# Input blocks laid out contiguously, expert pairs interleaved with the combine, and TensorE's warming calls moved, in a two-layer vision transformer

## The chip, the cores and the metric

The kernel runs on the 8 cores of one Trainium2 chip. Each core computes 4 of the 32 images on its own; no data passes between cores. The metric is the device time in microseconds of the slowest core. Engines of a core are named as in the profile: PE is TensorE (matmuls), PEld its weight loads, DVE VectorE, ACT ScalarE, POOL GpSimd, SP the engine that issues the DMAs.

## The reference

```python
h = tok(x, W, b, cls_token, pos_embedding)            # 37 tokens of 256 per image
h = layernorm(h + attn0(h, q, k, v, output_proj))     # 16 heads of 16, causal
h = layernorm(h + moe(h, Wr, We))                     # 8 experts 256x256, top 2, capacity 14
h = layernorm(h + attn1(h, w_q, w_k, w_v, w_o))       # 16 heads of 64, causal
h = layernorm(h + ffn(h, w_gate, w_up, w_down))       # quantised: relu(g)^2 * u, width 1024

def moe(x, Wr, We):        # shapes cut
    top_vals, top_idx = top_k(x @ Wr.T, 2);  w = softmax(top_vals)
    pos = running count of earlier (token, choice) pairs of the image for the same expert
    keep = pos < C         # C = int(37 * 2 / 8 * 1.5) + 1 = 14
    expert_in[e, pos] = x  # for the kept ones
    expert_out = expert_in[e] @ We[e]
    return sum_k w[k] * expert_out[top_idx[k], pos]
```

The feed-forward layer quantises its input rows to 8 bits (127 / largest magnitude of the row), its weights to -1, 0, 1 (by the mean magnitude of the matrix), and its hidden rows to 8 bits again.

## The kernel before

A core's 4 images are two pairs, g = 0 and 1. The tokens of a pair stand on 101 partitions (image a at partition 64 a, 37 tokens). Nearly every stage is written once for each pair, so that one pair's work on DVE and ACT lies beside the other's on PE. There is no tile framework: each engine has its own list of instructions, written out by hand at the end of its block (PE from `warm_up()`, ACT from `keep_q0()`, DVE from the memsets), and an engine takes its list in that order. Semaphores join the lists: `full[kind]` says that PE has filled a bank of PSUM, `drained[kind]` that it was copied out, `..._ready` that a tile in SBUF is there. Which of the eight banks a stage fills stands in the table `FILLINGS`, and `claim` waits until the bank's last holder was drained.

**Loads.** SP issues all loads at the start, in one queue: four chunks of the input with the token weights (`xw`, line 365; 128 partitions by 6 blocks of 148 tokens and 256 weight columns), the constants (line 366: identity, mask, position embedding, class token, token bias, router weights and tables), the two halves of the first layer's q and k weights (line 369), and then the other weights in order of use.

**Start.** PE runs 72 small matmuls (`warm_up`), then `embed` (24 PE instructions for the tokens), some warming matmuls, then `project0` for k and q. The embedding's result is copied by DVE in `keep_h0t` (line 997), which adds the positions; ahead of it on DVE stand the wait for the constants, the adds of bias and class token to the positions (lines 1273 and 1274) and three casts (1275 to 1277). ACT and PE wait for these casts by `tables_ready`.

**Warming calls.** `keep_warm(n, bank)` issues n matmuls of 128 x 128 by 512 columns of ones into a bank that is filled anew afterwards. It has no use but to keep PE busy. It stands ahead of `project0` (6), of the first pair's flips of h1, h2 and of the quantised x (`WARM_NORM`, 6 each), ahead of the places of the routing (4), on both sides of `xr_flip(1)` (2 each), and about the flips of the hidden rows. A flip is a transpose on PE.

**Routing and experts.** `h1_flip`, `route` (logits), `residual_moe`, then `places` counts earlier tokens by a matmul with a triangle, DVE turns this into one-hot slots (line 1129), `dispatch` gathers rows into the experts' slots by matmuls (the copies out of PSUM are `keep_xs` on ACT and DVE), `experts(g)` multiplies pair g's slots by the 8 experts' weights in two halves u of 4 experts, `spread_flip` flips the gates, and `combine(g)` adds the gated outputs to the residual. The outputs are copied by `keep_ys`, pair 0 on ACT and pair 1 on DVE (line 1083). DVE then takes each pair's layer norm (`norm1_front`, `norm1_back`, with the square root on POOL, line 1369), `h2_flip(g)` flips the result, and `values1` is the first matmul of the second layer: it needs the rounded halves h2t_hi (ACT) and h2t_lo (DVE, line 1072). `sum_sizes(0)` sums the magnitudes of the gate weights for their scale; DVE takes it up in `ternary_mean(0)` and `ternary_inverse(0)`, ahead of h2t_lo in its list.

**Feed-forward.** `xr_flip(g)` flips the quantised rows, `keep_xqt` (DVE, line 1189) copies them, `gate_up(g, u)` multiplies, ACT and DVE form the hidden rows (`relu_gate`, `square_gate`, `hidden`), and `down(g)` ends it. `keep_h3(g)` on ACT makes the residual for the last sum; `keep_h3(1)` stands ahead of the last copy `keep_hqt(1, 0)`.

Of the kernel before, what the change touches and what calls it, by code (L numbers as in the profile page):

```python
# [16 lines left out]
CORES, PAIRS = 8, 2  # L17
PER_SIDE = SIDE // PATCH
S = PER_SIDE * PER_SIDE + 1
# [3 lines left out]
GT = SLOT * (IMG - 1) + S  # L23
# [21 lines left out]
WARM_Q = 6  # L45
WARM_NORM = 6
WARM_ROUTE = 4
# [11 lines left out]
C_HALF = C_BEFORE + GT  # L59
C_IOTA = C_HALF + 2  # L60
C_PLACE = C_IOTA + E
C_POS = C_PLACE + CAP
C_CLS = C_POS + KD * S
C_TOKB = C_CLS + KD
C_WR = C_TOKB + KD
C_ALL = C_WR + KD * E

# [21 lines left out]
def vit_tower(nc, consts, xw, qk0w, v0w, o0w, we, qk1w, v1w, o1w, wg, wu, wd, out):  # L89
    ctx = ExitStack()  # L90
    with ctx:
        def sb(name, shape, dt=F32):
            return ctx.enter_context(nc.sbuf_tensor(name, shape, dt))
# [12 lines left out]
        half_of = cst[:, C_HALF:C_HALF + 2]  # L106
        iota = cst[0:GT, C_IOTA:C_IOTA + E]
        place_of = cst[0:GT, C_PLACE:C_PLACE + CAP]
        pos_t = cst[:, C_POS:C_POS + KD * S].rearrange("p (k s) -> p k s", k=KD)
        cls_t = cst[:, C_CLS:C_CLS + KD]  # L110
        tokb_t = cst[:, C_TOKB:C_TOKB + KD]
# [14 lines left out]
        space_xw = sb("space_xw", [128, KP * (T + D)])  # L126
        xw_t = space_xw[:, :].rearrange("p (k n) -> p k n", k=KP)
        x_in, tokw_t = xw_t[:, :, 0:T], xw_t[:, :, T:T + D]
        q1 = space_xw[:, 0:8 * T].rearrange("p (k t) -> p k t", k=8)
        k1 = space_xw[:, 8 * T:16 * T].rearrange("p (k t) -> p k t", k=8)  # L130
# [257 lines left out]
        def _(pe):  # L388
# [190 lines left out]
            def experts(g):  # L579

                ps = claim(pe, "ye", g)
                if g == 0:
                    pe.wait_ge(drained["xs"], 2)
                for u in range(2):
                    for k in range(KD):
                        for z in range(4):
                            e = 4 * u + z
                            if g == 0:
                                pe.wait_ge(w_in[f"we{e // 2}"], 16)
                            last = mm(ps[PLACES * z:PLACES * z + PLACES, u * D:(u + 1) * D], xs[:, g, k, e, :],  # L590
                                      we_t[:, e // 2, k, e % 2 * D:(e % 2 + 1) * D], k == 0, k == KD - 1)
                last.then_inc(full["ye"], 1)
# [185 lines left out]
            keep_warm(2, banks[6])  # L778
            xr_flip(1)
            keep_warm(2, banks[6])  # L780
# [13 lines left out]
        def _(act):  # L794
# [184 lines left out]
            keep_h3(0)  # L979
            relu_gate(1, 0)  # L980
# [8 lines left out]
            keep_h3(1)  # L989
            keep_hqt(1, 0)  # L990
        @block.vector
        def _(dve):
# [87 lines left out]

            def keep_ys():
                dve.wait_ge(full["ye"], 2)
                nc.vector.tensor_copy(ys[1][:, :, :], bank_of("ye", 1).rearrange("p (u d) -> p u d", u=2)).then_inc(ys_ready[1], 1)
# [187 lines left out]
            dve.wait_ge(w_in["const"], 16)  # L1271
# [33 lines left out]
            keep_ys()  # L1305
# [194 lines left out]
```

## Time and profile before

| | us |
|---|---|
| time, median of 3 runs | 97.07 (97.01 to 97.55) |
| the profiled execution's time | 96.94 |
| its span, first to last instruction (core 0, the slowest) | 95.0 |
| spans of the eight cores | 92.4 to 95.0 |
| PE busy, of core 0's span | 79.2 (83%), 937 instructions |
| DVE, ACT, POOL busy | 51.4, 43.2, 12.5 |
| share of PE in the chain that ended last | 59% (DVE 16%, DMA 8%, issue 6%, ACT 5%) |

### The profile page before, as it was taken

The numbers are of one execution on the slowest core, as the hardware profiler recorded it, in microseconds if no ns is written. First come the engines' busy times: TensorE is split into PE (matmuls) and PEld (weight loads), VectorE is DVE, ScalarE is ACT, GpSimd is POOL, SyncE is SP. The second block draws the span as 40 slices with busy tenths as digits, with TensorE's granted clock in tenths as the row PEclk, the third lists the DMA queues.
The fourth block names the chain that finished last, engine by engine and source line by source line (L and its number), as shares of the span: only waits on it lengthen the run. The fifth ranks groups of instructions, "written<-read, shape, count | busy, mean of one in ns | idle before, by whom it ended". The sixth has DMA issues, their size and how long they took to land.

```text
span 95.0 us, 2315 instructions; the slowest of 8 cores (92.4 to 95.0 us)
## 1 busy us (share of the span) xinstructions
PE 79.2 (83%) x937; PEld 60.7 (64%) x937; DVE 51.4 (54%) x140; ACT 43.2 (45%) x79; POOL 12.5 (13%) x38
## 2 busy tenths in 40 slices
PE   5989999699959769989599999899979729999700
PEld 5968589499536544556279899777968405447500
DVE  1000547855645359024816257288858683998761
ACT  6000010823324051255667849866880156899300
POOL 7920000000220000002200000000000069000040
PEclk9999999999997555599999999999999999999999
DMA  2989999999999999500000000000000000000003
GB/s 25 278 191 299 340 319 359 295 286 333 299 281 319 355 423 414 214 17 0 0 0 0 10 0 7 0 0 7 0 7 0 0 0 0 0 0 0 0 0 114
DMA packets 3690, 12.33 MB, mean 130 GB/s; under 512 B 352, under 2 KB 1504, under 8 KB 3040
## 3 DMA queue, kind: packets, MB, share of 16 engines
q1 hardware_dynamic: 3680, 12.19, 40.0%
q8 instruction: 7, 0.11, 0.5%
q14 instruction: 3, 0.02, 0.1%
HBM read 11.92 MB, written 0.26 MB: 128 GB/s over the span
## 4 chain that ended last, share of the span: by engine, by line
PE 59%; DVE 16%; DMA 8%; issue 6%; ACT 5%; SPq 2%; POOL 1%; POOLq 1%; DVEq 0%; ACTq 0%
PE psum L390 53%; DMA cst<-in_consts 8%; PE psum L400 3%; PE psum L495 3%; SPq L365 2%; DVE stats L1041 2%; DVE p L1015 2%; DVE nmax L1013 2%; POOL rstd L1369 1%; DVE h L1056 1%; DVE var_eps L1051 1%; ACT space_xw L796 1%; DVE stats L1159 1%; DVE mv L1044 1%; ACT p L811 1%
## 5 line engine op out<-in xcount | busy, mean ns | idle before, releaser
L1369 POOL TENSOR_TENSOR rstd<-var_eps,mhalf 101x1 f32<-101x1 f32 x8 | 4.6, 571 | 72.9 <-DVE var_eps L1051 53.0
L390 PE MATMUL psum<-ones_b 128*128 128x512 bf16 x44 | 12.0, 401 | 0.0
L390 PE MATMUL psum<-h2t,space_qk 128*128 128x148 f32 x64 | 8.5, 289 | 0.0
L390 PEld LDWEIGHTS psum<-h2t,space_qk 128*128 128x128 f32 x64 | 8.3, 188 | 0.1
L881 ACT ACTIVATE ff_raw<-ff_raw,magic_t,winv 128x1024 f32<-128x1024 f32 x6 | 7.3, 1237 | 0.5 <-DVE winv L1245 0.4
L390 PEld LDWEIGHTS psum<-ones_b 128*128 128x128 bf16 x44 | 4.4, 102 | 3.8 <-issue 0.5
L390 PE MATMUL psum<-we_raw,xs 128*32 128x256 f32 x64 | 6.1, 563 | 0.8 <-issue 0.8
L390 PE MATMUL psum<-space_xw 64*37 64x37 f32 (+1 forms) x152 | 5.7, 218 | 1.0 <-DMA space_xw<-in_xw 0.5
L1013 DVE TENSOR_REDUCE nmax<-psum 101x16 f32<-101x592 f32 x4 | 3.1, 772 | 6.0 <-PE psum L390 6.0
L875 ACT ACTIVATE wq<-ff_raw 128x1024 bf16<-128x1024 f32 x6 | 6.3, 1051 | 0.0
L390 PEld LDWEIGHTS psum<-space_xw 64*37 64x37 f32 (+1 forms) x152 | 4.9, 127 | 2.1 <-ACT space_xw L796 1.1
L796 ACT ACTIVATE q<-psum 128x296 f32<-128x296 f32 x1 | 0.4, 417 | 11.3 <-PE psum L390 11.3
L390 PEld LDWEIGHTS psum<-we_raw,xs 128*32 128x32 f32 x64 | 3.1, 160 | 3.6 <-issue 3.2
L390 PE MATMUL psum<-o1t,space_vo 128*128 128x148 f32 x32 | 4.5, 293 | 0.6 <-DVE o1t L1087 0.6
L390 PE MATMUL psum<-ones_b,few_ones 128*32 128x64 bf16 x72 | 4.0, 241 | 1.1 <-DVE ones_b L1262 1.1
L811 ACT ACTIVATE p<-p 101x592 f32<-101x592 f32 x4 | 2.8, 712 | 4.5 <-DVE p L1015 4.5
L390 PEld LDWEIGHTS psum<-o1t,space_vo 128*128 128x128 f32 x32 | 4.1, 188 | 0.7 <-DVE o1t L1087 0.7
L390 PEld LDWEIGHTS psum<-ones_b,few_ones 128*32 128x32 bf16 x72 | 3.9, 128 | 1.1 <-DVE ones_b L1262 1.1
L495 PE MATMUL psum<-cst,p 101*101 101x101 f32 x32 | 3.8, 261 | 0.9 <-ACT p L811 0.9
L1273 DVE TENSOR_SCALAR cst<-cst 128x36 f32<-128x36 f32 x2 | 0.5, 238 | 7.4 <-DMA cst<-in_consts 7.4
L390 PE MATMUL psum<-wq,xqt 128*101 128x512 bf16 x16 | 3.8, 380 | 0.6 <-issue 0.5
L390 PE MATMUL psum<-v1w_hi,h2t_hi 128*101 128x512 f32 x8 | 3.3, 418 | 1.2 <-DVE h2t_lo L1072 1.2
(170 smaller groups left out, 160.4 us busy)
## 6 DMA issues: line engine op xcount, KB each, us to landing
we_raw<-in_we SPq DMA_DIRECT2D x4, 512.0 KB, 12.6
space_qk<-in_qk1w SPq DMA_DIRECT2D x2, 1024.0 KB, 22.5
space_vo<-in_v1w SPq DMA_DIRECT2D x1, 1024.0 KB, 10.0
ff_raw<-in_wg SPq DMA_DIRECT2D x1, 1024.0 KB, 15.9
ff_raw<-in_wu SPq DMA_DIRECT2D x1, 1024.0 KB, 22.5
ff_raw<-in_wd SPq DMA_DIRECT2D x1, 1024.0 KB, 25.7
space_vo<-in_o1w SPq DMA_DIRECT2D x1, 1024.0 KB, 25.8
space_xw<-in_xw SPq DMA_DIRECT2D x2, 404.0 KB, 5.1
```

The costliest lines, as they stand in the source:

```text
L365: sp.dma_start(xw_t[:, c, :], xw[:, c, :]).then_inc(w_in[f"xw{i}"], 16)
L390: return nc.tensor.matmul(o, l, r, start=first, stop=last)
L400: last = nc.tensor.transpose(ps[0:size, i * step:i * step + GT], src[:, i * size:(i + 1) * size], (ident if id_ is None else id_)[0:GT, 0:GT])
L495: last = nc.tensor.transpose(banks[BANKS_OF[kind, b][m // 4]][0:GT, m % 4 * GT:(m % 4 + 1) * GT], pairs_of[:, m, 0:GT], ident[0:GT, 0:GT])
L796: return nc.scalar.activation(o, i, ACT.Copy, scale=scale)
L811: nc.scalar.activation(p[b][:, :, 0:S], p[b][:, :, 0:S], ACT.Exp).then_inc(p_exp[layer], 1)
L875: nc.scalar.activation(wq[:, i, c], ff_raw[i][:, c], ACT.Abs, accum_out=wabs[:, 2 * i + half:2 * i + half + 1]).then_inc(wabs_ready, 1)
L881: nc.scalar.activation(x, x, ACT.Identity, scale=winv[:, i:i + 1], bias=magic_t[:, :]).then_inc(wround, 1)
L1013: nc.vector.tensor_reduce(nmax[b][:, :, :], half_banks(f"s{layer}", b), AX.X, ALU.max, negate=True).then_inc(nmax_ready[layer], 1)
L1015: nc.vector.tensor_tensor(score_rows(b), half_banks(f"s{layer}", b), nmax[b][:, :, :].unsqueeze(3).to_broadcast([GT, 2, 8, S]), ALU.add).t ...
L1041: nc.vector.bn_stats(stats[g][:, i, :], src).then_inc(ln_stats, 1)
L1369: nc.gpsimd.tensor_tensor(rstd[g][:, i:i + 1], var_eps[g][:, i:i + 1], mhalf[0:GT, :], ALU.pow).then_inc(ln_rstd, 1)
```

## The change

The diff does this:

- The input chunks and the two q/k weight halves are laid out in memory so that each load reads one contiguous block. Each partition still reads the same runs.
- Positions, class token, token bias and the table `half_of` move from the constants to the first input chunk (40 KB more in it, as much less in the constants). The constants' load is issued behind the q/k weights. On DVE the position adds wait for the first chunk, and the three casts come behind `keep_h0t`.
- `experts` is cut in its halves: `experts(0, 0)`, `experts(0, 1)`, the gate flips, `experts(1, 0)`, `combine(0)`, `experts(1, 1)`, warming, `combine(1)`, `h2_flip(0)`, `sum_sizes(0)`. So the gate flips and pair 0's combine come ahead of the end of pair 1's experts, and the flip of h2 comes ahead of the weight sums. Both copies `keep_ys` are on ACT.
- Warming calls: ahead of `project0` 4 (was 6); between the two flips of h1 2 (new); ahead of the places 3 (was 4); ahead of `combine(1)` 3 (new); ahead of `h2_flip(0)` none (was 6); ahead of `values1` 2 (new); ahead of `xr_flip(0)` 11 (was 6); about `xr_flip(1)` none (was 2 and 2).
- `keep_h3(1)` on ACT moves ahead, behind `keep_h3(0)`.

```diff
@@ -42,9 +42,13 @@
-WARM_Q = 6
+WARM_Q = 4
 WARM_NORM = 6
-WARM_ROUTE = 4
+WARM_YS = 3
+WARM_HT = 2
+WARM_FFN = 11
+WARM_ROUTE = 3
+WARM_FLIP = 2
...
@@ -74,8 +78,8 @@
-    ("xs", 0, 4, 5), ("ye", 0, 6), ("ye", 1, 7), ("gt", 0, 0), ("gt", 1, 1), ("wsum", 0, 4),
-    ("h2t", 0, 6), ("v1", 0, 7), ("h2t", 1, 5), ("v1", 1, 0),
+    ("xs", 0, 4, 5), ("ye", 0, 6), ("gt", 0, 0), ("gt", 1, 1), ("ye", 1, 7),
+    ("h2t", 0, 6), ("wsum", 0, 4), ("v1", 0, 7), ("h2t", 1, 5), ("v1", 1, 0),
...
@@ -358,15 +362,18 @@
+        def blocks(w, start, width):
+            return w[start:start + 128 * width].rearrange("(p n) -> p n", p=128)
+
         @block.sync
         def _(sp):
             for i in range(len(CHUNKS)):
-                c = slice(CHUNK_AT[i], CHUNK_AT[i + 1])
-                sp.dma_start(xw_t[:, c, :], xw[:, c, :]).then_inc(w_in[f"xw{i}"], 16)
-            sp.dma_start(cst[:, :], consts).then_inc(w_in["const"], 16)
+                c = slice(i and X_AT + CHUNK_AT[i] * (T + D), X_AT + CHUNK_AT[i + 1] * (T + D))
+                sp.dma_start(space_xw[:, c], blocks(xw, 128 * c.start, c.stop - c.start)).then_inc(w_in[f"xw{i}"], 16)
             for i, kind in ((1, "k0"), (0, "q0")):
                 c = slice(i * D, (i + 1) * D)
-                sp.dma_start(qk0w_t[:, :, c], qk0w[:, :, c]).then_inc(w_in[kind], 16)
+                sp.dma_start(qk0w_t[:, :, c], blocks(qk0w, 128 * KD * D * i, KD * D).rearrange("p (k n) -> p k n", k=KD)).then_inc(w_in[kind], 16)
+            sp.dma_start(cst[:, :], consts).then_inc(w_in["const"], 16)
...
@@ -535,8 +542,7 @@
-                if g == 0:
-                    keep_warm(WARM_NORM, ps)
+                keep_warm((WARM_NORM, WARM_FLIP)[g], ps)
...
@@ -576,20 +582,20 @@
-            def experts(g):
-
-                ps = claim(pe, "ye", g)
+            def experts(g, u):
+
+                ps = claim(pe, "ye", g) if u == 0 else bank_of("ye", g)
                 if g == 0:
                     pe.wait_ge(drained["xs"], 2)
-                for u in range(2):
-                    for k in range(KD):
-                        for z in range(4):
-                            e = 4 * u + z
-                            if g == 0:
-                                pe.wait_ge(w_in[f"we{e // 2}"], 16)
-                            last = mm(ps[PLACES * z:PLACES * z + PLACES, u * D:(u + 1) * D], xs[:, g, k, e, :],
-                                      we_t[:, e // 2, k, e % 2 * D:(e % 2 + 1) * D], k == 0, k == KD - 1)
-                last.then_inc(full["ye"], 1)
+                for k in range(KD):
+                    for z in range(4):
+                        e = 4 * u + z
+                        if g == 0:
+                            pe.wait_ge(w_in[f"we{e // 2}"], 16)
+                        last = mm(ps[PLACES * z:PLACES * z + PLACES, u * D:(u + 1) * D], xs[:, g, k, e, :],
+                                  we_t[:, e // 2, k, e % 2 * D:(e % 2 + 1) * D], k == 0, k == KD - 1)
+                if u == 1:
+                    last.then_inc(full["ye"], 1)
...
@@ -601,8 +607,6 @@
-                if g == 0:
-                    keep_warm(WARM_NORM, ps)
...
@@ -667,7 +671,7 @@
-                    keep_warm(WARM_NORM, ps)
+                    keep_warm(WARM_FFN, ps)
...
@@ -739,14 +743,18 @@
-            experts(0)
-            experts(1)
+            experts(0, 0)
+            experts(0, 1)
             spread_flip(0)
             spread_flip(1)
+            experts(1, 0)
             combine(0)
+            experts(1, 1)
+            keep_warm(WARM_YS, bank_of("gt"))
             combine(1)
+            h2_flip(0)
             sum_sizes(0)
-            h2_flip(0)
+            keep_warm(WARM_HT, bank_of("gt", 1))
...
@@ -775,9 +783,7 @@
-            keep_warm(2, banks[6])
             xr_flip(1)
-            keep_warm(2, banks[6])
...
@@ -831,9 +837,9 @@
-            def keep_ys():
-                act.wait_ge(full["ye"], 1)
-                copy(ys[0][:, :, :], bank_of("ye", 0).rearrange("p (u d) -> p u d", u=2)).then_inc(ys_ready[0], 1)
+            def keep_ys(g):
+                act.wait_ge(full["ye"], g + 1)
+                copy(ys[g][:, :, :], bank_of("ye", g).rearrange("p (u d) -> p u d", u=2)).then_inc(ys_ready[g], 1)
...
@@ -934,10 +940,11 @@
-            keep_ys()
+            keep_ys(0)
             keep_spread(0)
             keep_spread(1)
             size_sum(0, 1)
+            keep_ys(1)
...
@@ -977,6 +984,7 @@
+            keep_h3(1)
...
@@ -986,7 +994,6 @@
-            keep_h3(1)
...
@@ -1268,15 +1271,16 @@
-            dve.wait_ge(w_in["const"], 16)
+            dve.wait_ge(w_in["xw0"], 16)
             for k in range(KD):
                 nc.vector.tensor_scalar(pos_t[:, k, 1:S], pos_t[:, k, 1:S], tokb_t[:, k:k + 1], None, ALU.add).then_inc(pos_ready, 1)
                 nc.vector.tensor_scalar(pos_t[:, k, 0:1], pos_t[:, k, 0:1], cls_t[:, k:k + 1], None, ALU.add).then_inc(pos_ready, 1)
-            nc.vector.tensor_copy(ident_b[:, :], ident).then_inc(tables_ready, 1)
-            nc.vector.tensor_copy(before_b[:, :], before_f).then_inc(tables_ready, 1)
-            nc.vector.tensor_copy(mask_b[:, :], mask_f).then_inc(tables_ready, 1)
             dve.wait_ge(pos_ready, 2 * KD)
             keep_h0t()
+            dve.wait_ge(w_in["const"], 16)
+            nc.vector.tensor_copy(ident_b[:, :], ident).then_inc(tables_ready, 1)
+            nc.vector.tensor_copy(mask_b[:, :], mask_f).then_inc(tables_ready, 1)
+            nc.vector.tensor_copy(before_b[:, :], before_f).then_inc(tables_ready, 1)
```

## Rows read from the trace of the kernel before

**Rows 1.** Granted clock and DMA traffic of core 0 in forty slices of 2.375 us, whole span.

```profile
PEclk9999999999997555599999999999999999999999
...
GB/s 25 278 191 299 340 319 359 295 286 333 299 281 319 355 423 414 214 17 0 0 0 0 10 0 7 0 0 7 0 7 0 0 0 0 0 0 0 0 0 114
```

**Rows 2.** Span and mean granted clock of four of the eight cores.

```profile
core 0: 95.0 us, clock 0.944
core 1: 92.4 us, clock 0.964
...
core 4: 93.1 us, clock 0.979
...
core 7: 93.2 us, clock 0.964
```

**Rows 3.** Granted clock of core 1 in forty slices, whole span.

```profile
PEclk9999999999999999999999999999999985999985
```

**Rows 4.** Granted clock of core 4 in forty slices, whole span.

```profile
PEclk9999999999999995899999999999999999999998
```

**Rows 5.** Timeline of core 0 at 46 us: start, length, engine, operation, idle before.

```profile
46.92 0.45 PE L390 MATMUL psum<-v1w_hi,h2t_hi 128*101 128x512 f32 x1 [1.16 <-DVE h2t_lo L1072]
```

**Rows 6.** Timeline of core 1, from 9 to 12 us.

```profile
9.96 0.24 DVE L1273 TENSOR_SCALAR cst<-cst 128x36 f32<-128x36 f32 x1 [7.52 <-DMA cst<-in_consts]
```

**Rows 7.** Timeline of core 4, from 9 to 12 us.

```profile
10.01 0.77 PE L390 MATMUL psum<-space_xw 128*128 128x148 f32 x4 [0.48 <-DMA space_xw<-in_xw]
...
10.40 0.24 DVE L1273 TENSOR_SCALAR cst<-cst 128x36 f32<-128x36 f32 x1 [7.95 <-DMA cst<-in_consts]
...
11.92 0.29 PE L390 MATMUL psum<-h0t,space_w 128*128 128x148 f32 x1
```

**Rows 8.** Timeline of core 4, from 42 to 47 us.

```profile
45.11 0.44 PE L390 MATMUL psum<-v1w_hi,h2t_hi 128*101 128x512 f32 x1 [1.16 <-DVE h2t_lo L1072]
```

**Rows 9.** Timeline of core 0, from its start to 22 us.

```profile
7.24 2.46 PE L390 MATMUL psum<-space_xw 128*128 128x148 f32 x16 [0.54 <-DMA space_xw<-in_xw]
...
9.82 0.24 DVE L1273 TENSOR_SCALAR cst<-cst 128x36 f32<-128x36 f32 x1 [7.37 <-DMA cst<-in_consts]
...
11.16 2.26 PE L390 MATMUL psum<-h0t,space_w 128*128 128x148 f32 x16 [0.17 <-DVE h0t L997]
```

**Rows 10.** Timeline of core 0, from 24 to 32 us.

```profile
27.56 0.36 PE L400 MATMUL psum<-cst,h 101*128 101x101 f32 x2 [0.55 <-DVE h L1056]
...
29.72 1.88 PE L390 MATMUL psum<-ones_b 128*128 128x512 bf16 x4
```

**Rows 11.** Timeline of core 1, whose clock stays full here, from 30 to 44 us.

```profile
33.46 3.66 PE L390 MATMUL psum<-we_raw,xs 128*32 128x256 f32 x64 [0.76 <-issue]
...
35.45 0.60 ACT L796 ACTIVATE ys<-psum 128x512 f32<-128x512 f32 x1 [1.14 <-PE psum L390]
...
37.48 0.57 ACT L796 ACTIVATE spread_t<-psum 128x202 f32<-128x202 f32 x2 [1.43 <-PE psum L400]
...
37.87 1.97 PE L390 MATMUL psum<-ys,spread_t 128*101 128x256 f32 x8 [0.26 <-ACT spread_t L796]
...
39.68 0.50 PE L390 MATMUL psum<-wabs,ones 128*128 128x1 f32 x4
...
41.39 0.39 PE L400 MATMUL psum<-cst,h 101*128 101x101 f32 x2
...
42.94 0.45 PE L390 MATMUL psum<-v1w_hi,h2t_hi 128*101 128x512 f32 x1 [1.15 <-DVE h2t_lo L1072]
```

**Rows 12.** Timeline of core 0, from 68 to 95 us.

```profile
74.60 1.46 PE L390 MATMUL psum<-ones_b 128*128 128x512 bf16 x6
...
77.62 0.39 PE L400 MATMUL psum<-cst,space_qk 101*128 101x101 f32 x2 [1.57 <-DVE space_qk L1184]
...
81.13 0.36 DVE L1189 TENSOR_SCALAR xqt<-psum 128x202 bf16<-128x202 f32 x1
...
87.76 0.41 ACT L796 ACTIVATE h<-nh 101x256 f32<-101x256 f32 x1
```

More of the change, by code:

```diff
@@ L58 @@
 C_MASK, C_BEFORE = 128, 128 + S
-C_HALF = C_BEFORE + GT
-C_IOTA = C_HALF + 2
+C_IOTA = C_BEFORE + GT
 C_PLACE = C_IOTA + E
[L62 to L65, printed above, removed]
+C_WR = C_PLACE + CAP
 C_ALL = C_WR + KD * E
+X_CLS = KD * S
+X_TOKB = X_CLS + KD
+X_HALF = X_TOKB + KD
+X_AT = X_HALF + 2
 GU_ORDER = ((0, 1, 2, 3), (0, 2, 1, 3))
@@ L105, in vit_tower @@
         before_f = cst[0:GT, C_BEFORE:C_BEFORE + GT]
-        half_of = cst[:, C_HALF:C_HALF + 2]
         iota = cst[0:GT, C_IOTA:C_IOTA + E]
         place_of = cst[0:GT, C_PLACE:C_PLACE + CAP]
-        pos_t = cst[:, C_POS:C_POS + KD * S].rearrange("p (k s) -> p k s", k=KD)
-        cls_t = cst[:, C_CLS:C_CLS + KD]
-        tokb_t = cst[:, C_TOKB:C_TOKB + KD]
         wr_t = cst[:, C_WR:C_WR + KD * E].rearrange("p (k e) -> p k e", k=KD)
@@ L123, in vit_tower @@
         nmagic_t = sb("nmagic_t", [128, 1])
-        space_xw = sb("space_xw", [128, KP * (T + D)])
-        xw_t = space_xw[:, :].rearrange("p (k n) -> p k n", k=KP)
+        space_xw = sb("space_xw", [128, X_AT + KP * (T + D)])
+        pos_t = space_xw[:, 0:KD * S].rearrange("p (k s) -> p k s", k=KD)
+        cls_t = space_xw[:, X_CLS:X_CLS + KD]
+        tokb_t = space_xw[:, X_TOKB:X_TOKB + KD]
+        half_of = space_xw[:, X_HALF:X_HALF + 2]
+        xw_t = space_xw[:, X_AT:].rearrange("p (k n) -> p k n", k=KP)
         x_in, tokw_t = xw_t[:, :, 0:T], xw_t[:, :, T:T + D]
-        q1 = space_xw[:, 0:8 * T].rearrange("p (k t) -> p k t", k=8)
-        k1 = space_xw[:, 8 * T:16 * T].rearrange("p (k t) -> p k t", k=8)
+        q1 = space_xw[:, X_AT:X_AT + 8 * T].rearrange("p (k t) -> p k t", k=8)
+        k1 = space_xw[:, X_AT + 8 * T:X_AT + 16 * T].rearrange("p (k t) -> p k t", k=8)
         space_w0 = sb("space_w0", [128, KD * 4 * D])
@@ L1079, in v1w_low @@
                 nc.vector.tensor_tensor(v1w_part[1][:, c], v1w_raw[:, c], v1w_part[0][:, c].bitcast(F32), ALU.subtract).then_inc(v1w_lo_ready, 1)
-            def keep_ys():
-                dve.wait_ge(full["ye"], 2)
-                nc.vector.tensor_copy(ys[1][:, :, :], bank_of("ye", 1).rearrange("p (u d) -> p u d", u=2)).then_inc(ys_ready[1], 1)
             def keep_o1t(b):
@@ L1304, in _ @@
             v1w_low(1)
-            keep_ys()
             norm1_front(0)
@@ L1452 @@
     consts[:, C_PLACE:C_PLACE + CAP] = np.arange(CAP) - TAKEN
+    consts[:, C_IOTA:C_IOTA + E] = np.arange(E)
+    consts[:, C_WR:C_WR + KD * E] = rows(a["L0_ffn_Wr"].T, KD).reshape(128, -1)
     part = np.arange(128)
+    early = np.zeros((128, X_AT), np.float32)
+    early[:, 0:KD * S] = a["L0_tok_pos_embedding"].reshape(S, KD, 128).transpose(2, 1, 0).reshape(128, -1)
+    early[:, X_CLS:X_CLS + KD] = a["L0_tok_cls_token"].reshape(KD, 128).T
+    early[:, X_TOKB:X_TOKB + KD] = a["L0_tok_b"].reshape(KD, 128).T
     for par in range(2):
-        consts[:, C_HALF + par] = part // D0 % 2 == par
-    consts[:, C_IOTA:C_IOTA + E] = np.arange(E)
-    consts[:, C_POS:C_POS + KD * S] = a["L0_tok_pos_embedding"].reshape(S, KD, 128).transpose(2, 1, 0).reshape(128, -1)
-    consts[:, C_CLS:C_CLS + KD] = a["L0_tok_cls_token"].reshape(KD, 128).T
-    consts[:, C_TOKB:C_TOKB + KD] = a["L0_tok_b"].reshape(KD, 128).T
-    consts[:, C_WR:C_WR + KD * E] = rows(a["L0_ffn_Wr"].T, KD).reshape(128, -1)
+        early[:, X_HALF + par] = part // D0 % 2 == par
     heads0 = [4 * j + 2 * t_ + par for t_ in range(2) for j in range(4) for par in range(2)]
@@ L1477 @@
         "consts": consts,
-        "qk0w": rows(qk0, KD),
+        "qk0w": np.concatenate([rows(qk0, KD)[:, :, i * D:(i + 1) * D].ravel() for i in range(2)]),
         "v0w": rows(a["L0_attn_v_heads"].T[:, cols_v0], KD),
@@ L1489, with in_blocks @@
     shared = {f"in_{name}": np.ascontiguousarray(v) for name, v in data.items()}
-    maps = [{"in_xw": np.ascontiguousarray(np.concatenate([xp[c], tokw], 2)), **shared} for c in range(CORES)]
+    def in_blocks(x):
+        at = [0] + [X_AT + CHUNK_AT[i + 1] * (T + D) for i in range(len(CHUNKS))]
+        return np.concatenate([x[:, at[i]:at[i + 1]].ravel() for i in range(len(CHUNKS))])
+    maps = [{"in_xw": in_blocks(np.concatenate([early, np.concatenate([xp[c], tokw], 2).reshape(128, -1)], 1)), **shared} for c in range(CORES)]
     nc = _bacc.Bacc("TRN2", target_bir_lowering=False, num_devices=1)
```

## The prediction, made before the changed kernel ran

> **What bounds the kernel now.** I read the profile in this order: spans and clocks of the cores, the clock in slices, then the timeline of the stages that the diff touches. The time is that of the slowest core. The cores do the same work, yet their spans run from 92.4 to 95.0 us [rows 2]. What parts them is TensorE's granted clock: it is at its full level (2.4 GHz) nearly everywhere and at the half level (1.2 GHz) in stretches that lie elsewhere on each core. Core 0 is at half for some four slices from 29.7 us, the routing and the experts [rows 1]; core 4 from about 34.5 to 38 us [rows 4]; core 1 not there, but from 75.5 to 79 us, in the feed-forward layer [rows 3]. TensorE is busy 83% of the span and holds 59% of the chain of waits, so a half clock is paid nearly in full.
>
> The price of these stretches comes from counting between the same two instructions. From the position add (L1273) to the first matmul of the second layer's values, core 0 takes 46.92 - 9.82 = 37.10 us [rows 5, 9], core 4 45.11 - 10.40 = 34.71 [rows 7, 8] and core 1, at full clock, 42.94 - 9.96 = 32.98 [rows 6, 11]. So core 0's long stretch costs 4.1 us and core 4's short one 1.7. From there to the end core 0 needs 95.0 - 46.92 = 48.1 and core 1 92.4 - 42.94 = 49.5 [rows 2, 5, 11]: the one in the feed-forward layer costs 1.4.
>
> **Start.** Before, the position adds, three casts and the first token copy stand on DVE behind the constants, which land at 9.8 on core 0, while its embedding matmuls end at 9.7; the k projection starts at 11.16 [rows 9]. After, the adds wait only for the first input block, so the token copy (0.3 us a half) can start as the embedding ends. What is late next are the warming calls: six take 1.46 us [rows 12], so four 0.97. That gives 9.7 + 0.97 = 10.7 for the projection on core 0, a gain of 0.5. On core 4 the last input chunk's matmuls end only at 10.01 + 0.77 = 10.8, and with the warms the projection starts at 11.75, where it starts at about 11.9 now [rows 7]: the gain is 0.1. The first block grows by 40 KB, 3% of the input, some 0.2 us of its 7 us of loading. Net: between -0.1 (a loss, core 4) and +0.3 (core 0). I take 0.1, near core 4, as such a late core decides the span. The constants now queue behind both projection weights and land by estimate at 11.2 to 12 us, where the q weights land now; behind that wait on DVE are the casts and k0_of, on ScalarE q0, none of them needed before the q projection ends at 13.4 [rows 9]: nothing, with 1 us in reserve.
>
> Blocks in memory: the loads ran at 191 GB/s in the slice from 4.75 us and at 414 to 423 later [rows 1]. If the new layout of memory cured that, chunks would come 1 us and more sooner; TensorE's embedding then gives back at most about 1.0 (0.5 us of waiting between chunks on core 0, more on core 4). If it cures nothing, 0. I take 0, as each partition's run keeps its 3232 bytes and only the distance between runs changes. The Trainium skill (DMA: Bandwidth & Descriptors, "Why a DMA increments its semaphore by 16 and not by 1") says that one descriptor moves one contiguous run of the last dimension; by that rule the blocks leave the transfers as they were and gain 0, against up to 1.0 by the rate of the later slices.
>
> **Routing.** Two warms stand between the two flips of h1, now 27.56 - 27.0 us of idle wait for DVE [rows 10]: 0.43 to 0.49 us in a gap of 0.56, cost 0 to 0.1. Three warms for four ahead of the places: on core 1 gains 0.05, as the wait for the choice ends with the last warm; at half clock, where four take 1.88 [rows 10], 0.4. I take 0.05 in all.
>
> **Experts, combine, flip.** By core 1, at full clock [rows 11]. Now: experts 33.46 to 37.12, flips of the gates and their copies, combine(0) at 37.87, flip of h2 3.52 us later at 41.39, values 1.55 later at 42.94. After: the first pair's experts end as its copy starts now, 35.45; gate flips (about 0.5 us, hidden under nothing), half of the second pair's experts (3.66 / 4 = 0.92), so combine(0) at 36.8, 1.1 sooner; its inputs (copy of ys 0.60, of the gates 0.57 / 2) are there at 36.5. Then on TensorE: combine 1.0, the other experts 0.92, three warms 0.73, combine(1) 1.0: 40.4. The layer norm's chain for h2(0) is ready at 36.8 + 3.5 = 40.3. So the flip comes at 40.4, 1.0 sooner. The copy of ys(1) moves from DVE to ScalarE behind size_sum(0, 1); queued behind it is size_sum(1, 0), 1.2 us, and then the copy of h2t, which is not wanted until 40.9: free, with 0.2 in reserve. sum_sizes moves behind the flip. Its matmuls (load to end 0.7 us, [rows 11] shows the 0.50) end at about 41.4, and on DVE wmean and winv stand ahead of h2t_lo: 0.3 us that the flip's lead gives back. Gain 0.7; bounds 0.3 (ScalarE or the second copy comes late) and 1.0 (sum_sizes hidden).
>
> **Feed-forward.** Eleven warms for six: 74.60 + 2.7 = 77.3, and the flip waits until 77.62 [rows 12]: free at full clock. The four warms about xr_flip(1) go. They cover nothing that is late: the next matmuls wait for xqt(1), copied at 81.13 behind hidden(0, 0) [rows 12]. Gain 0. keep_h3(1) leaves the place before the last hqt copy (0.41 us, [rows 12]); that copy's flips end about 88.05 and it starts at 88.24, so 0.15 is gained.
>
> **Sum of the moves**: 0.1 + 0.05 + 0.7 + 0.15 = 1.0 us.
>
> **The clock.** This is the larger term. Core 0's clock fell after a stretch with three waits (for h1 twice, for the choice) in which TensorE ran transposes and matmuls of 8 columns; the new warms fill the widest wait. Core 1's fell after the wait of 76.1 - 77.6 (core 0's times), which eleven warms fill. I expect both falls gone. Core 4's came after the dispatch with its two waits for slots and for xs; nothing is added there and one warm ahead of it is taken away. I expect that fall to stay on some of the eight cores. The slowest core then looks like core 4, 93.1 us [rows 2], or like core 7 (93.2, a late start and a feed-forward stretch as core 1's), 93.2 - 1.4 + 1.7 = 93.5 if it falls at the dispatch instead. Between them, as any core can be the one: 92.9. Less 1.0: 91.9. The profiled execution's 96.94 us is 1.94 above its span and 0.13 below the median of the three: 91.9 + 1.9 = **93.8 us**.
>
> **The rivals.**
> (1) No half clock anywhere before the end: core 7's 93.2 - 1.4 - 1.0 = 90.8, 92.7 in time; with faster blocks 92.2. For it: two of three kinds of fall are covered. Against: the dispatch is as thin as before. 16%.
> (2) The warms don't do what they are for; the clock still falls at 29.7 us on a core. Then 95.0 - 1.0 = 94.0, 95.9 in time. For it: 0.43 us is a small share of what is idle there, and the routing has one warm fewer. 18%.
> (3) The moves give back what they gain and the clock as in (2): sum_sizes and ScalarE's order eat the 0.7, the larger first block the 0.1: 96.9, the same. 6%.
> (4) Slower: core 0's low stretch ends at 40 us, after the dense second half of the experts [rows 1]. In the new order that half is cut by gate flips and a combine that waits for copies. If the clock then stays at half through both combines, up to the values, another 1.7 to 3.4 us are lost: 95.0 - 1.0 + 1.7 to 3.4 = 95.7 to 97.4, 97.6 to 99.3 in time. It decides only where a core is already low when the experts begin and the combine's waits are exposed. 6%.
>
> **How the numbers follow.** Forecast 54% (its own range 92.9 to 94.8), rivals 16, 18, 6 and 6. The range must hold (1) to (2): 92.0 to 96.0. Half a per cent (0.5 us) is about what a measurement of this kernel can tell. Faster by more: 54 + 16 + 18 = 88%, of which I give 2 to the same: 86. Same 8, slower 6.
>
> **What would show it.** Position adds at about 5 us, the projection's start by 0.1 to 0.5 sooner; combine(0) under 1.4 us after the first pair's copy starts; the flip of h2 right behind combine(1); h2t_lo behind winv; no half clock at 29.7 and 75.5 us, one at 34 on some core. It would be wrong if the clock fell at new places, such as in the embedding, where the wait for the second chunk grows, or behind xr_flip(1), where four warms are gone.

## The result, and the profile after

The changed kernel takes 93.74 us (median of 6 runs, 93.4 to 94.41) where the kernel before took 97.31 in the same runs (median of 6, one of them at 102.1; 97.07 without that one); the ratio is 0.9655, with a 95% interval of 0.9593 to 0.9718. The forecast was 93.8 us, from a kernel at 97.07. The profiled execution took 93.73 us; its slowest core is core 5, with a span of 91.6 us where it was 95.0. Some executions of every kernel run longer, over 1.5% above its fastest or with one die's cores behind the other's at a lower granted clock, and the times given for the runs below leave them out unless it is said.

The spans and mean granted clocks of all cores of the changed kernel; they answer to [rows 2]:

```profile
core 0: 89.3 us, clock 0.979
core 1: 90.2 us, clock 0.980
core 2: 90.3 us, clock 0.995
core 3: 91.2 us, clock 0.962
core 4: 89.9 us, clock 0.982
core 5: 91.6 us, clock 0.978
core 6: 88.7 us, clock 0.983
core 7: 89.8 us, clock 0.983
```

The two longest, 3 and 5, are those with a fall of the clock on the way. The granted clock in forty slices of core 5, of 2.29 us each, to be read against [rows 1, 4], and of core 1, against [rows 3]:

```profile
PEclk9999999999999975999999999999999999999998
```

```profile
PEclk9999999999999999999999999999999999999965
```

Core 5 is at half from 33.0 to 36.4 us and core 3 from 33.1 to 36.5. The others have no fall before 85 us, where TensorE has little left to do. Nothing falls any more at 29 us and nothing at 75 us.

The start on core 0 of the changed kernel (timeline; it answers to [rows 9]):

```profile
3.89 0.60 SPq L376 DMA_DIRECT2D cst<-in_consts  x1
...
4.65 0.27 DVE L1276 TENSOR_SCALAR space_xw<-space_xw 128x36 f32<-128x36 f32 x1 [2.20 <-DMA space_xw<-in_xw]
...
5.04 4.41 PE L397 MATMUL psum<-space_xw 128*128 128x148 f32 x24
...
9.28 1.03 PE L397 MATMUL psum<-ones_b 128*128 128x512 bf16 x4
9.30 0.53 DVE L1004 TENSOR_TENSOR h0t<-psum,space_xw 128x148 f32<-128x148 f32 x2 [4.02 <-PE psum L397]
...
10.14 2.18 PE L397 MATMUL psum<-h0t,space_w 128*128 128x148 f32 x16
...
11.34 0.23 DVE L1281 CAST ident_b<-cst 128x128 bf16<-128x128 f32 x1 [1.50 <-DMA cst<-in_consts]
...
12.43 0.42 ACT L802 ACTIVATE q<-psum 128x296 f32<-128x296 f32 x1 [10.21 <-PE psum L397]
```

The position adds are done at 5.3 us, the token copy starts as the embedding ends, the projection starts at 10.14 instead of 11.16. The constants are there at 11.34, and ScalarE's copy of q0 still waits for the projection alone. From the end of the embedding's matmuls to that copy it is 2.99 us (9.44 to 12.43), and so on all eight cores; in the kernel before it was 3.42 to 4.13, in the mean 3.71.

From the experts to the values on core 1, at full clock (it answers to [rows 11]):

```profile
33.08 1.93 PE L397 MATMUL psum<-we_raw,xs 128*32 128x256 f32 x32 [0.76 <-issue]
...
35.45 1.07 PE L397 MATMUL psum<-we_raw,xs 128*32 128x256 f32 x16
...
36.45 1.11 PE L397 MATMUL psum<-ys,spread_t 128*101 128x256 f32 x4
...
37.48 1.07 PE L397 MATMUL psum<-we_raw,xs 128*32 128x256 f32 x16
...
38.49 0.82 PE L397 MATMUL psum<-ones_b 128*128 128x512 bf16 x3
38.62 0.60 ACT L802 ACTIVATE ys<-psum 128x512 f32<-128x512 f32 x1 [1.46 <-PE psum L397]
...
39.37 1.08 PE L397 MATMUL psum<-ys,spread_t 128*101 128x256 f32 x4
...
40.28 0.34 PE L407 MATMUL psum<-cst,h 101*128 101x101 f32 x2
...
40.48 0.43 DVE L1048 BATCH_NORM_STATS2 stats<-psum 101x6 f32<-101x256 f32 x1 [0.57 <-PE psum L397]
...
40.89 0.33 ACT L802 ACTIVATE h2t_hi<-psum 128x202 fp32r<-128x202 f32 x1
...
41.56 0.16 DVE L1248 RECIPROCAL winv<-wmean 128x1 f32<-128x1 f32 x1
...
41.64 0.37 DVE L1079 TENSOR_TENSOR h2t_lo<-h2t,h2t_hi 128x202 fp32r<-128x202 f32 x1
...
42.16 0.45 PE L397 MATMUL psum<-v1w_hi,h2t_hi 128*101 128x512 f32 x1 [0.72 <-DVE h2t_lo L1079]
```

combine(0) now starts 3.37 us after the first expert (36.45 - 33.08; before, 4.41), the flip of h2 7.20 after it (before, 7.93), the values 9.08 (before, 9.48).

The feed-forward layer of core 0 (it answers to [rows 12]):

```profile
68.82 2.54 PE L397 MATMUL psum<-ones_b 128*128 128x512 bf16 x11
...
71.85 0.39 PE L407 MATMUL psum<-cst,space_qk 101*128 101x101 f32 x2 [0.49 <-DVE space_qk L1187]
...
75.36 0.36 DVE L1192 TENSOR_SCALAR xqt<-psum 128x202 bf16<-128x202 f32 x1
...
75.83 1.90 PE L397 MATMUL psum<-wq,xqt 128*101 128x512 bf16 x8 [1.00 <-DVE xqt L1192]
...
81.92 0.86 PE L407 MATMUL psum<-cst,space_vo 101*128 101x101 f32 x8
...
82.47 0.60 ACT L921 ACTIVATE hqt<-psum,nmagic_t 128x404 bf16<-128x404 f32 x1 [0.38 <-PE psum L407]
...
83.21 1.05 PE L397 MATMUL psum<-wq,hqt 128*101 128x256 bf16 x8 [0.43 <-ACT hqt L921]
```

Eleven warming calls end 0.5 us ahead of the flip at 71.85. The second pair's matmuls start behind the copy of xqt(1) as before.

Where the 3.4 us between the slowest cores went, by landmarks of core 0 before and core 5 after: to the copy of q0 0.3 (13.52 to 13.18); from there to the first expert 1.8 (35.01 - 13.52 = 21.49 to 32.85 - 13.18 = 19.67); experts to values 1.2 (46.92 - 35.01 = 11.91 to 43.56 - 32.85 = 10.71, with the fall that is left); the rest nothing (48.03 and 48.05).

### The profile page after: what moved, and what is told of

Read it like the earlier page. It is cut to its first block, busy times and chain, and to the rows that moved or that the text cites. A ratio compares the mean times of both kernels' runs of the same rounds, so it can differ in the third digit from the quotient of the medians.

```text
span 91.6 us, 2315 instructions; the slowest of 8 cores (88.7 to 91.6 us)
## 1 busy us (share of the span) xinstructions
PE 76.7 (84%) x936; PEld 58.9 (64%) x936; DVE 50.9 (56%) x139; ACT 43.7 (48%) x80; POOL 12.5 (14%) x38
## 4 chain that ended last, share of the span: by engine, by line
PE 64%; DVE 14%; DMA 8%; issue 5%; ACT 5%; SPq 1%; POOLq 1%; DVEq 0%; ACTq 0%
PE psum L397 56%; DMA space_xw<-in_xw 8%; PE psum L407 4%; PE psum L502 3%; DVE p L1022 2%; DVE nmax L1020 2%; DVE stats L1048 1%; ACT space_xw L802 1%; SPq L372 1%; DVE stats L1162 1%; DVE var_eps L1058 1%; ACT p L817 1%; DVE space_qk L1197 1%; POOLq L95 1%; ACT space_qk L895 1%
## 5 line engine op out<-in xcount | busy, mean ns | idle before, releaser
L397 PE MATMUL psum<-ones_b 128*128 128x512 bf16 x43 | 10.9, 379 | 0.0
L1048 DVE BATCH_NORM_STATS2 stats<-psum 101x6 f32<-101x256 f32 x4 | 1.7, 430 | 5.2 <-PE psum L397 5.2
L1260 DVE TENSOR_SCALAR wq<-ff_raw 128x2048 bf16<-128x2048 f32 x3 | 3.7, 1217 | 0.8 <-ACT ff_raw L887 0.8
## 6 DMA issues: line engine op xcount, KB each, us to landing
space_vo<-in_v1w SPq DMA_DIRECT2D x1, 1024.0 KB, 10.2
```

The lines of the kernel that those rows point to most:

```text
L397: return nc.tensor.matmul(o, l, r, start=first, stop=last)
L1048: nc.vector.bn_stats(stats[g][:, i, :], src).then_inc(ln_stats, 1)
L1260: nc.vector.tensor_scalar(wq[:, i, :], ff_raw[i][:, :], ROUND, 1.0, ALU.subtract, ALU.min).then_inc(wclip, 1)
```

## The experiments

My theory had two parts: the warming calls put an end to two kinds of clock fall, and the moves shorten the start and the stretch from experts to values. Each experiment below undoes one part, does one alone, or carries one further. A stretch between two instructions of the same core is compared over kernels, since times of single executions move with the cores' falls and with the landing of the input, and since the runs were spread over several chips.

**Warming calls undone.** The changed kernel with these calls as before.

```diff
-WARM_FFN = 11
-WARM_ROUTE = 3
-WARM_FLIP = 2
+WARM_FFN = 6
+WARM_ROUTE = 4
+WARM_FLIP = 0
...
+            keep_warm(2, banks[6])
             xr_flip(1)
+            keep_warm(2, banks[6])
```

> The changed kernel with the warming calls of the routing and the feed-forward layer as before (none between the flips of h1, 4 ahead of the places, 6 ahead of the first flip of x, 2 and 2 about the second); all moves stay. Theory (the new warms hold the clock): on some cores the clock falls to half at about 28 to 29.5 us, and on others at 73 to 76 us, and the slowest core loses 1.4 to 4.1 us as before: about 95.5 us, 1.5 to 2.5 us above the changed kernel. Rival (the falls depend on the moves, or went by chance): no half clock before the dispatch, 93.7 us.

The profiled execution took 96.82 us. Its granted clock in forty slices, core 7 (the slowest) and core 1:

```profile
PEclk9999999999998555599999999999999999999985
```

```profile
PEclk9999999999999999999999999999999985899985
```

Half clock from 29.4 us on cores 0 and 2, 29.2 on core 5, 30.0 on core 7; from 75.3 on core 1; from 33 to 34 on cores 3, 4 and 6. On cores 0, 2 and 7 it lasts 10.2 us, and from the first expert to the values they need 11.1 to 11.5 us. Three executions took 94.68, 95.17 and 95.55 us, 0.9 to 1.8 above the changed kernel, a little less than expected; in two of them too the slowest core has a mean clock of 0.946, as core 0 had before (0.944), with spans of 93.2 and 93.3 us. The moves alone don't keep the clock. Their ratio to the kernel before, 0.9818 (0.9616 to 1.002), doesn't show a gain; what they gain is seen in stretches only, such as 9.07 us from experts to values on core 1.

**Warming calls alone.** The kernel before with these calls as in the change.

```diff
-WARM_ROUTE = 4
+WARM_ROUTE = 3
+WARM_FLIP = 2
+WARM_FFN = 11
...
-            keep_warm(2, banks[6])
             xr_flip(1)
-            keep_warm(2, banks[6])
```

> The kernel before with only the new warming calls of the routing and the feed-forward layer (2 between the flips of h1, 3 ahead of the places, 11 and none in the feed-forward layer). Theory: no core at half clock at 29 us or at 75 us, one or several at half from about 34 us; the slowest core 92.6 to 93.2 us in span, 94.5 to 95.3 us in time, 2.0 to 2.8 below the kernel before. Rival (the warms do nothing, the moves made the gain): 97 us.

Core 1, one of the two slowest, in forty slices:

```profile
PEclk9999999999999985899999999999999999999997
```

Falls at 33.9 to 34.8 us on four cores, nowhere else before 88 us. The longest span of the profile is 93.7 us, 0.5 above the range expected: on both slowest cores the copy of q0 starts at 14.8 and 14.9 us, where the latest of the kernel before had 14.2. Two executions took 94.64 and 95.78. Against the 97.07 us of the kernel before, the calls alone bring 1.3 to 2.4 us of the 3.3.

**The start undone, but for the layout.**

```diff
+            sp.dma_start(cst[:, :], consts).then_inc(w_in["const"], 16)
             for i, kind in ((1, "k0"), (0, "q0")):
...
-            sp.dma_start(cst[:, :], consts).then_inc(w_in["const"], 16)
...
             dve.wait_ge(w_in["xw0"], 16)
+            dve.wait_ge(w_in["const"], 16)
...
+            nc.vector.tensor_copy(ident_b[:, :], ident).then_inc(tables_ready, 1)
+            nc.vector.tensor_copy(mask_b[:, :], mask_f).then_inc(tables_ready, 1)
+            nc.vector.tensor_copy(before_b[:, :], before_f).then_inc(tables_ready, 1)
             dve.wait_ge(pos_ready, 2 * KD)
             keep_h0t()
-            dve.wait_ge(w_in["const"], 16)
-            nc.vector.tensor_copy(ident_b[:, :], ident).then_inc(tables_ready, 1)
...
-WARM_Q = 4
+WARM_Q = 6
```

> The changed kernel with its start undone but for the layout in memory: constants ahead of the q and k weights again, position adds, casts and token copy behind the constants, 6 warming calls ahead of the projections. Theory (the start gains by its order on DVE and the two warms less): the copy of q0 begins at 13.6 to 13.9 us (mean of the cores) instead of 13.1, the time is 0.6 to 0.8 us above the changed kernel. Rival (the layout in memory made the start's gain): the copy of q0 stays near 13.1 us, the time near 93.7.

The positions stay in the first input chunk here, but their adds wait for the constants again, by the added line. Core 0; its DVE is to be read against the start of the changed kernel above:

```profile
10.04 0.24 DVE L1277 TENSOR_SCALAR space_xw<-space_xw 128x36 f32<-128x36 f32 x1 [7.59 <-DMA cst<-in_consts]
...
10.92 0.52 DVE L1004 TENSOR_TENSOR h0t<-psum,space_xw 128x148 f32<-128x148 f32 x2
...
13.74 0.42 ACT L802 ACTIVATE q<-psum 128x296 f32<-128x296 f32 x1 [11.52 <-PE psum L397]
```

The copy of q0 starts at 13.7 to 14.4 us on the eight cores, 14.0 in the mean; in the kernel before the mean was 13.8, in the run with the warming calls alone, which has the same old start, 14.4. In seven profiles with the changed start and blocks (a core whose clock fell in the embedding left out) it is 12.8 to 13.5, 13.2 on average. These means move with the landing of the input. From the end of the embedding's matmuls to the copy, which leaves the landing out, it is 3.42 to 4.44 us here, 3.73 in the mean, against 2.99. On the two cores with 3.42 the constants held nothing up; so 0.43 of the 0.74 are the two calls, and the rest is the wait for the constants and what stood behind it on DVE. 94.52 us (94.33 to 94.70), ratio to the kernel before 0.9738 (0.9634 to 0.9841). So the order on DVE and in the queue and the two warms less make 0.7 to 0.8 us, with the blocks in place in both. The theory holds: the time is 0.8 above the changed kernel, the copy of q0 a little later than expected.

**Rows in memory**, twice, the second beside the changed kernel on one chip.

```diff
-                sp.dma_start(space_xw[:, c], blocks(xw, 128 * c.start, c.stop - c.start)).then_inc(w_in[f"xw{i}"], 16)
+                sp.dma_start(space_xw[:, c], xw[:, c]).then_inc(w_in[f"xw{i}"], 16)
...
-                sp.dma_start(qk0w_t[:, :, c], blocks(qk0w, 128 * KD * D * i, KD * D).rearrange("p (k n) -> p k n", k=KD)).then_inc(w_in[kind], 16)
+                sp.dma_start(qk0w_t[:, :, c], qk0w[:, :, c]).then_inc(w_in[kind], 16)
...
```

> The changed kernel with the input and the q and k weights laid out in memory row by row as before; queue order and all else as changed. Theory (each partition's run is the same, so the transfers are): first matmuls, token copy and copy of q0 start as in the changed kernel within the scatter of the cores (mean of the copy of q0 13.1 us), 93.7 us. Rival (blocks load faster): input chunks land 0.3 to 1 us later, and so does all behind them; 94.1 to 94.7 us.

> The changed kernel once more, for a second look at the start beside the next run on the same chip: mean start of q0's copy over the eight cores 13.1 to 13.4 us; half clock at 33 to 35 us on one to four cores and nowhere else before 84 us.

> The rows in memory once more, beside the run of the changed kernel on the same chip. If the layout is worth nothing, the mean start of q0's copy agrees within 0.2 us; if blocks load faster, it is 0.3 us or more later here, as the first look had it (13.7 without the core whose clock fell, against 13.1 and 13.4).

Means of q0's copy: rows 13.7 and 13.4 us, leaving out in each one core whose clock fell at 8.2 or 8.3 us; the changed kernel 13.0 and, on the chip of the second run with rows, 13.35. There the two agree, and with the old start blocks (14.0) lie between the two profiles with rows (13.8 and 14.4). The landing of the last input chunk says the same without TensorE: rows 9.82 and 9.58 us in the mean of the cores, the seven profiles with blocks and the changed start 8.97 to 9.61; on the second chip rows 9.58, blocks 9.49, 9.53 and 9.61; on the first rows 9.82 and 9.80, blocks 9.48 and 9.57. A gain of the layout isn't shown; one of up to 0.3 us can't be excluded. The prediction's 0 for runs of equal length is in line with the pair on one chip. By the Trainium skill (DMA: Bandwidth & Descriptors, "Why a DMA increments its semaphore by 16 and not by 1") one descriptor moves one contiguous run of the last dimension; by that, equal runs at another distance make equal descriptors, and the pair agrees with it. Times: rows 93.88 to 94.28 us, and 95.53 on the second chip, where core 0 has the early fall and a second one; the changed kernel 94.54 there. Whether the layout has to do with the early fall stays open: it was seen in both profiles with rows (core 0 of the second below) and in one of the seven with blocks and the changed start.

```profile
PEclk9997599999999996699999999999999999999975
```

**Experts in one piece**, with combines, weight sums and the copy of ys(1) as before.

```diff
...
             experts(0, 0)
             experts(0, 1)
+            experts(1, 0)
+            experts(1, 1)
             spread_flip(0)
             spread_flip(1)
-            experts(1, 0)
             combine(0)
-            experts(1, 1)
-            keep_warm(WARM_YS, bank_of("gt"))
             combine(1)
-            h2_flip(0)
             sum_sizes(0)
-            keep_warm(WARM_HT, bank_of("gt", 1))
+            keep_warm(WARM_NORM, bank_of("gt"))
+            h2_flip(0)
...
```

> The changed kernel with experts, gate flips, combines, weight sums and the copy of ys(1) in the order before, with the 6 warms ahead of the flip of h2 and without the 3 and 2. Theory: from the first experts' matmul to the first values' matmul 9.5 us instead of 9.1 on a core at full clock, 94.1 us (0.4 more). Rival (the interleaving gained the larger part, as the combine comes 1.1 us sooner): 10 us or more between them, 94.7 us.

On core 0, at full clock, the first expert starts at 32.62 and the values at 42.17: 9.55 us, against 9.08 in the changed kernel; combine(0) comes 4.41 us after the first expert, as before. 94.19 us (93.61 to 94.50), ratio 0.966 (0.961 to 0.9711). The interleaving is worth 0.4 to 0.5 us.

**The scale behind h2t_lo.** What stood between the 1.1 us by which combine(0) comes sooner and the 0.4 that arrive?

```diff
-            ternary_mean(0)
-            ternary_inverse(0)
             h2t_low(0)
+            ternary_mean(0)
+            ternary_inverse(0)
```

> The changed kernel with the mean and inverse of the gate weights' scale behind h2t_lo(0) on DVE. Theory (my step: these two stand ahead of h2t_lo): from the first experts' matmul to the first values' matmul 8.8 us instead of 9.1 on a core at full clock; time 0.2 to 0.3 us lower, which the change of the slowest core's clock may hide. Rival (h2t_lo waits for the second pair's statistics in any case and the ternary rounding becomes late on ACT): 9.1 us stays, or later stages give it back.

On core 0, at full clock, 32.48 to 41.28: 8.80 us, 0.28 less, and from there to the last result 45.5 us against 45.5 on core 1 of the changed kernel: nothing is given back. The times (93.28 and 94.37) don't show it, as five cores of this profile had the fall at 33 us.

**Warms at the dispatch.**

```diff
                 claim(pe, "xs")
+                keep_warm(2, bank_of("xs"))
                 pe.wait_ge(drained["place"], 1)
...
-                if g == 0:
+                if (g, u) == (0, 0):
+                    keep_warm(3, ps)
                     pe.wait_ge(drained["xs"], 2)
```

> The changed kernel with 2 more warming calls ahead of the dispatch (after the places, while DVE writes the slots) and 3 more ahead of the first experts (while xs is copied). Theory (the fall that is left, at 33 to 35 us on some cores, comes of these two waits): no core at half clock before 84 us, the slowest core's span 1.0 to 1.6 us shorter: 92.2 to 92.7 us in time; from slots to experts nothing is late (2.44 us as before). Rival (the fall comes of something else, such as the small matmuls themselves): falls at 33 to 35 us stay on some cores, 93.7 us. Second rival (the warms delay dispatch or experts): slots to experts grows by 0.1 to 0.4 us.

Core 0, from slots to experts, and the clock of core 2, which alone fell, at 7.9 us:

```profile
30.52 0.59 PE L397 MATMUL psum<-ones_b 128*128 128x512 bf16 x2
30.67 0.39 DVE L1134 TENSOR_TENSOR slot_of<-psum,cst 101x224 f32<-101x224 f32 x1 [0.31 <-PE psum L397]
...
31.12 1.15 PE L397 MATMUL psum<-slot_of,h 37*128 37x112 f32 x16
...
32.20 0.82 PE L397 MATMUL psum<-ones_b 128*128 128x512 bf16 x3
...
32.31 0.62 DVE L1076 COPY xs<-psum 128x448 f32<-128x448 f32 x1 [0.61 <-PE psum L397]
...
32.99 1.29 PE L397 MATMUL psum<-we_raw,xs 128*32 128x256 f32 x20
```

```profile
PEclk9997599999999999999999999999999999999996
```

No core falls between 12 and 86 us, here and in the two further profiles with these calls below: 0 of 24 cores, where 23 of the 72 cores of the nine other profiles with the new calls of routing and feed-forward have this fall. 93.11 us (92.78 to 93.62), ratio 0.9463 (0.9371 to 0.9555). The time from slots to experts shrank: 2.32 us (32.99 - 30.67) against 2.44 (33.08 - 30.64 on core 1 of the changed kernel). The theory holds; the second rival had the wrong sign. Which of the two waits the fall comes of isn't separated.

**Both additions**, the best version found.

> Both additions together: the warms at the dispatch and the scale behind h2t_lo(0). Theory: they add up, as one holds the clock and the other shortens the way to the values: 9.1 to 8.8 us from experts to values, slots to experts 2.3 us, no half clock between 12 and 84 us; 92.6 to 92.9 us, 1.0 below the changed kernel. Rival (the shorter way moves the falls elsewhere): some core at half between 35 and 84 us, 93.7 us.

```profile
core 4: 88.5 us, clock 0.980
...
core 6: 89.5 us, clock 0.980
```

Those are its shortest and longest cores: once no core falls, all eight lie within 1.0 us. Experts to values on core 1: 32.40 to 41.19, 8.79 us. 91.86 us (91.64 to 92.14), ratio to the kernel before 0.9421 (0.9373 to 0.9468): it beats both kernels, the changed one by some 1.9 us, though that was measured on another chip. This is 0.7 below the range expected, and more than the two additions explain: the scale brought 0.28 us, but the median is 1.25 below that with the warms at the dispatch alone. Here the copy of q0 starts at 12.8 us in the mean, there at 13.4, on another chip and with one core's early fall. By the ratios to the kernel before (0.9421 and 0.9463) the two runs are 0.4 us apart.

**And warms in the embedding**, 2 behind each of the first two chunks' matmuls.

```diff
+                    if i < 2:
+                        keep_warm(2, banks[7])
```

> As the run before, and 2 warming calls behind the matmuls of the first input chunk and 2 behind those of the second. Theory: the fall seen at 8 us on a core with a late second chunk goes, and the slowest core gains up to 1 us in executions where such a core is the slowest; 92.3 to 92.8 us. Rival (a chunk that is there waits behind the warms): copy of q0 0.2 to 0.4 us later on average, 92.9 to 93.1 us.

TensorE on core 0:

```profile
6.57 0.59 PE L397 MATMUL psum<-ones_b 128*128 128x512 bf16 x2
...
7.00 1.17 PE L397 MATMUL psum<-space_xw 128*128 128x148 f32 x8
...
8.01 0.59 PE L397 MATMUL psum<-ones_b 128*128 128x512 bf16 x2
...
8.44 1.18 PE L397 MATMUL psum<-space_xw 128*128 128x148 f32 x8
```

The matmuls of the second chunk start straight behind the calls, 0.38 us after its landing at 6.62, where it is 0.04 or 0.05 on a core that waits for the chunk: a chunk that is there waits. 92.58 us (92.46 to 93.02), 0.7 above the version without, on the same chip and with no overlap of the single times; ratio 0.9481 (0.9435 to 0.9527). The time lies in the theory's range, but both ranges were set from a slower version than was measured; against that version the calls gain nothing. That they are to blame for all of the loss isn't shown. The copy of q0 starts 0.4 us later in the mean (13.2 against 12.8), as the rival said. But 0.27 of it is that the last chunk itself landed later (9.24 against 8.97); from that landing to the end of the embedding the mean grew from 0.81 to 0.96 us, by 0.2 to 0.5 on three cores and not at all on the slowest, core 7. So the rival's mechanism is seen and costs 0.15 us in the mean; whether the later landing is chance stays open. No early fall was in this profile, but none was in that of the version without, so what the calls do against it stays open too.

**keep_h3(1) in its old place.**

> The changed kernel with keep_h3(1) back ahead of the last copy keep_hqt(1, 0). By my step the last copy starts 0.15 us later and so does the end. Rival, by the trace of the changed kernel (that copy waits 0.38 us for its flips with nothing ahead of it): from the first matmul of down(0) to the last res 5.65 us as in the changed kernel.

From the first matmul of down(0) to the last res, core 0 takes 86.90 - 81.26 = 5.64 us, the changed kernel 86.67 - 81.03 = 5.64; the last copy starts at once behind keep_h3(1), 0.55 us after the first of its flips, as in the changed kernel (82.47 - 81.92). The move is worth nothing. No core of this execution had the fall at 33 us: 93.06 us.

## Why the prediction was right, and where its steps missed

- **Clock**, the larger term: as forecast in kind and place. The falls at 29 and 75 us are gone because of the warming calls (undone they return, alone they suffice: in twelve profiles with the calls no core of 96 has one of the two, in the two profiles without them four of eight cores each fall at 29 us, and four and one at 75), the one behind the dispatch stays on some cores and sets the slowest one. Its price was put at 1.7 us from core 4 [rows 4, 7, 8]; on cores 3 and 5 experts to values took 10.64 and 10.71 us against 9.08, so 1.6. That this fall comes of the two waits at the dispatch, only argued then, is shown by the warms put there.
- **Start**: 0.1 us was forecast, 0.7 to 0.8 came. The step that failed is "I take 0.1, near core 4, as such a late core decides the span". Core 4's own gain was mis-sized: the warming calls were counted as 0.97 us behind the embedding's end, but the first starts 0.17 us ahead of it and the projection 0.69 behind it (9.45 to 10.14 on core 0 above). So where the constants hold nothing up, as on core 4, 3.42 us from the embedding's end to the copy of q0 became 2.99, 0.4 less; in the mean of the cores it was 0.7. And the late end of core 4's embedding, 10.8 us [rows 7], was one draw of when the input lands, not a property of the core that will be the slowest; it was the fall at the dispatch that chose that core. The constants came at 11.34 us on core 0 and held nothing up.
- **Experts to values**: 0.7 forecast, 0.4 measured. combine(0) came at 3.37 us, forecast 3.34. But the flip came 0.73 us sooner, not 1.0. From combine(0) to the flip it took 3.83 us (36.45 to 40.28) for the 3.6 of the sum: the second pair's half of the experts took 1.01 where 0.92 stood, and combine(1) starts 0.88 behind the first of the three calls where 0.73 stood, as it waits for ScalarE's copy of ys(1) (38.62 + 0.60, then 39.37). Behind the flip 0.33 were given back, where I had 0.3: the statistics of the second pair and then wmean and winv stand ahead of h2t_lo, and moving those two gave 0.28.
- **Routing** 0.05: from q0's copy to the first expert, core 1 went from 19.79 to 19.60 us, 0.2. Mis-sized: 0.09 of it lies between the two flips of h1 (0.94 us apart before, 0.85 now with the calls between them, the effect named at the end), and 0.10 at the places, where one call fewer had been put at 0.05.
- **Tail** 0.15: failed. I had the flips for the last hqt copy end at 88.05 and the copy held up to 88.24 by keep_h3(1). But it starts 0.55 us after the first of them with keep_h3(1) ahead of it or not, and now waits 0.38 us for them with nothing ahead: keep_h3(1) had been covered, and its move gave 0.
- **Feed-forward** 0, ScalarE's order in the experts 0: held.

The moves' sum was 1.0 and is by these stretches 1.3 to 1.4 (0.7 or 0.8, 0.2, 0.4). So the span was forecast at 91.9 us and came at 91.6. That the times agree to 0.1 us (93.8 and 93.74) is partly luck: the start gave some 0.6 more than forecast, the experts and the tail 0.45 less, and 2.1 us lay around the span of the profiled execution (93.73 - 91.6) where 1.94 had. Rival (1), no half clock, was right about its price: 92.7 forecast, 93.06 in the one execution of keep_h3(1) in its old place, where no core had the fall. Rivals (2) to (4) did not come.

## What to carry to other kernels

On a chip whose cores do equal work, look at each core's granted clock before any chain: the slowest core was slow by its clock, and the place to mend was the thin stretch ahead of each fall, not the stretch that ran slow. Fill waits that end on another engine with dummy matmuls just short of the wait; in a wait that ends on a DMA they may delay what has already come. When a stage is moved ahead, add the waits between all its pieces and ask which engine's list stands between its result and the next stage: here two tiny scale operations kept 0.28 us.

## What the runs showed that I had not expected

A matmul that has waited behind warming calls starts sooner than one behind an idle TensorE. From the end of the slots on DVE to the dispatch it took 0.14 us in the changed kernel (30.64 + 0.39 to 31.17) and 0.06 with two warms in the gap (30.67 + 0.39 to 31.12); from the end of xs to the experts 0.11 and 0.06 (on core 5, 32.12 + 0.62 to 32.85; 32.31 + 0.62 to 32.99). And the clock can fall within the embedding, at 8 us, on a core whose second chunk comes late (core 2 of the run with warms at the dispatch waited until 7.8 us for it): it put the copy of q0 at 14.7 us where the other cores had 12.8 to 13.8. It isn't the lateness alone, as core 7 of the same run waited until 8.1 us and did not fall.

The line PEclk shows full clock up to the first change on record, and there the durations say more. In the run with the scale behind h2t_lo the first chunk landed on core 7 at 5.7 us, and the 8 PE instructions on it and the 8 on the second took 2.1 and 2.0 us (starts at 5.73, 7.86 and 9.83), where 8 take 1.0 on core 0 of the changed kernel (7.11 to 8.12). So this core was still at the lower level until nearly 10 us, though its line has a 9 in these slices; it cost the embedding 0.6 us, by its last chunk's landing.
